# One set of list reads for both weight loads of an item, and down weights asked for five items ahead

**Trace summary.** One profiled execution on the slowest core, in us unless ns is written; L12 is line 12 of the kernel. 1 busy time (PEld: TensorE's weight loads), 2 busy tenths in 40 slices (PEclk: granted clock), 3 DMA queues, 4 the chain that ended last, 5 costly groups with the idle time before them and its releaser, 6 DMA issues.

```text
span 1078.3 us, 19159 instructions
## 1 busy us (share of the span) xinstructions
PE 1001.2 (93%) x5440; PEld 834.6 (77%) x5441; DVE 667.9 (62%) x998; ACT 539.6 (50%) x885; POOL 272.0 (25%) x186
## 2 busy tenths in 40 slices
PE   6999899999999869999999998799999998888886
PEld 5788799898898758888888876578778776667663
DVE  5655665566755567777777755466567655565555
ACT  5444666566665454555555525312455444454441
POOL 1200222122120133323332315200233322222220
PEclk9999999999999989999999999899999999999999
DMA  9100452332215041222121044105679788977885
GB/s 311 30 0 1 115 187 66 97 97 78 64 53 128 1 146 60 77 78 78 60 72 63 20 154 127 39 1 200 207 208 288 224 260 275 280 228 240 277 267 184
DMA packets 75278, 144.00 MB, mean 134 GB/s; under 512 B 13444, under 2 KB 40452, under 8 KB 74992
## 3 DMA queue, kind: packets, MB, share of 16 engines
q1 hardware_dynamic: 67392, 131.48, 37.4%
q0 software_dynamic: 7856, 12.16, 5.3%
HBM read 146.14 MB, written 14.02 MB: 149 GB/s over the span
## 4 chain that ended last, share of the span: by engine, by line
PE 55%; SPq 17%; issue 14%; DVE 5%; DMA 3%; ACT 3%; POOL 2%; DVEq 0%; POOLq 0%; ACTq 0%
PE ps L316 14%; PE ps L317 14%; PE ps L318 14%; SPq L852 10%; PE ps L677 6%; SPq L1022 2%; PE ps L881 2%; DMA w_raw<-in_w 2%; SPq L1025 2%; SPq L1026 1%; POOL wo_l L456 1%; PE ps L736 1%; PE ps L743 1%; PE ps L753 1%; PE ps L349 1%
## 5 line engine op out<-in xcount | busy, mean ns | idle before, releaser
L895 DVE TENSOR_TENSOR w_l<-w_raw,w_h 128x1408 fp32r<-128x1408 f32 x76 | 123.6, 1641 | 67.3 <-ACT w_h L891 61.8
L891 ACT ACTIVATE w_h<-w_raw 128x1408 fp32r (+1 forms) x76 | 103.0, 1374 | 85.2 <-DMA w_raw<-in_w 77.5
L316 PE MATMUL ps<-w_h,xeT_h 128*128 x288 | 100.7, 350 | 28.3 <-DVE w_l L895 28.0
L881 PE MATMUL ps<-w_and_lists,hT 128*128 (+3 forms) x264 | 121.4, 595 | 0.0
L699 POOL TENSOR_TENSOR lw_l<-lw_raw,lw_h 128x1024 fp32r<-128x1024 f32 x32 | 77.0, 2413 | 146.7 <-ACT lw_h L695 146.2
L997 POOL DMA_INDIRECT xe<-xn_scratch,take x37 | 39.4, 1065 | 255.7 <-DVE ob L964 177.2
L317 PE MATMUL ps<-w_l,xeT_h 128*128 x288 | 96.3, 334 | 0.0
L318 PE MATMUL ps<-w_h,xeT_l 128*128 x288 | 96.2, 334 | 0.0
L316 PEld LDWEIGHTS ps<-w_h,xeT_h 128*128 128x128 f32 x288 | 57.1, 198 | 35.0 <-issue 34.8
L881 PEld LDWEIGHTS ps<-w_and_lists,hT 128*128 128x128 f32 (+1 forms) x264 | 48.1, 190 | 43.8 <-issue 43.1
L316 PE MATMUL ps<-xT_hi,lw_h 128*128 128x512 f32 x192 | 77.4, 403 | 0.0
(11 more groups left out here) (306 smaller groups left out, 2590.5 us busy)
## 6 DMA issues: line engine op xcount, KB each, us to landing
w_raw<-in_w SPq DMA_DIRECT2D x78, 704.0 KB
w_and_lists<-in_w SPq DMA_DIRECT2D x38, 512.0 KB
w_and_lists<-in_w SPq DMA_DIRECT2D x38, 192.0 KB
rkB<-rk_scratch SPq DMA_DIRECT2D x56, 128.0 KB, 3.2
wq_raw<-in_Wq SPq DMA_DIRECT2D x8, 512.0 KB, 4.8
wo_raw<-in_Wo SPq DMA_DIRECT2D x16, 256.0 KB, 2.8
lw_raw<-in_kwT SPq DMA_DIRECT2D x8, 512.0 KB, 3.3
lw_raw<-in_qwT SPq DMA_DIRECT2D x8, 512.0 KB, 3.3
```

What stands on the lines that cost most here:

```text
L316: nc.tensor.matmul(out_ap, lh, rh, start=first, stop=False)
L881: m = e.matmul(ps[:, 6 + k, :], hT[r, k, c, :], w2_raw[r, slot(w), c, :], start=c == 0, stop=c == FC - 1)
L891: e.activation(w13_h[:, k, n, :, :], w13_raw[:, slot(raw), n, :, :], ACT.Copy).then_inc(w13_hi_s, 1)
L895: e.tensor_tensor(w13_l[:, k, n, :, :], w13_raw[:, slot(raw), n, :, :], w13_h[:, k, n, :, :], ALU.subtract).then_inc(w13_ready, 1)
```

**Timings so far.**

| | before |
|---|---|
| time, median of 3 runs | 1078.55 us (1078.08 to 1078.91) |
| profiled execution | 1080.13 us, span 1078.3 us |
| TensorE busy (matmul) | 1001.2 us, 93% of the span |
| VectorE, ScalarE, GpSimd busy | 667.9, 539.6, 272.0 us |
| granted TensorE clock, mean | 0.98 |
| HBM read and written | 146.14 MB, 14.02 MB, 149 GB/s over the span |
| SyncE waiting for a semaphore, 770 to 1078 us, largest entries | 10.6 us for the last sums, 3.2 us once for a down product (L1059) |
| ScalarE waiting for up weights to land, same stretch | 77.5 us in 43 waits |

**Computes.**

```python
def _moe(xf, gate_w, w1, w2, w3):
    ...
    h = jax.nn.silu(jnp.einsum('ecd,edi->eci', xb, w1)) * jnp.einsum('ecd,edi->eci', xb, w3)
    ob = jnp.einsum('eci,eid->ecd', h, w2).reshape(E * CAP, D)
    ...
    y_pairs = ob[buf_idx] * w_s[:, None]
    y = jnp.zeros((T, D), xf.dtype).at[t_s].add(y_pairs)
    return y
...
x = x + _L0_ffn_ref(_layernorm(x, axis=-1), L0_ffn_gate_w, L0_ffn_w1, L0_ffn_w2, L0_ffn_w3, ...)
```

**Patch.** SyncE reads an item's expert, its load condition, its raw slot and how long the slot is held in one helper, and passes the four values to both load helpers. In the loop a turn now asks for the up and the down weights of the same item, five ahead; before, the down weights were those of the item before it and read their own four values. The waits of each load are what they were for its item. Ahead of the loop the first values are read in groups, and the down weights of item 6 are asked for before the loop. The counts waited for at the end go up by one for the down loads.

```diff
--- before.py
+++ after.py
@@ -1032,13 +1032,18 @@
 
 
 
-        def ex_load_w13(e, m, k, before):
-
+        def ex_values(e, m):
+
+            static = isinstance(m, int) and m < 4
             ex, new = item_value(e, EXPERT, m, E - 1), item_value(e, LOADED, m)
-            static = isinstance(m, int) and m < 4
             raw, held = (m, 0) if static else (raw_slot(e, m), item_value(e, HELD, m, 3))
+            return ex, new, raw, held
+
+        def ex_load_w13(e, m, k, before, values):
+
+            ex, new, raw, held = values
             for n, w in enumerate((w1_r, w3_r)):
-                if not static:
+                if not isinstance(m, int) or m >= 4:
                     e.wait_ge(w13_ready, m * 2 + (held * 2 + (n - 3)))
                     e.sem_inc(acc_turn, 1)
                 elif m >= 2:
@@ -1046,19 +1051,18 @@
                 e.wait_ge(w13_in[k][n], before * 16)
                 load_w13(e, k, n, raw, w[bass.ds(ex, 1)].rearrange("e p c f -> p (e c) f"), cond=new)
 
-        def ex_load_w2(e, m, k, before):
-
-            ex, new = item_value(e, EXPERT, m, E - 1), item_value(e, LOADED, m)
-            w = m if isinstance(m, int) and m < 4 else raw_slot(e, m)
+        def ex_load_w2(e, m, k, before, values):
+
+            ex, new, raw, held = values
             if isinstance(m, int) and m < 2:
                 e.wait_ge(d_ps, TT * (m + 1))
             elif isinstance(m, int) and m < 4:
                 e.wait_ge(small_ps, PS_TOKENS)
             else:
-                e.wait_ge(d_ps, m + item_value(e, HELD, m, 3) + (NSH - 3))
+                e.wait_ge(d_ps, m + held + (NSH - 3))
                 e.sem_inc(acc_turn, 1)
             e.wait_ge(w2_in[k], before * 32)
-            load_w2(e, k, w, w2_r[bass.ds(ex, 1)].rearrange("e p c d -> p (e c) d"),
+            load_w2(e, k, raw, w2_r[bass.ds(ex, 1)].rearrange("e p c d -> p (e c) d"),
                     w2_t[bass.ds(ex, 1)].rearrange("e p d -> p (e d)"), cond=new)
 
         def last_turn(e):
@@ -1185,22 +1189,27 @@
             e.wait_ge(scratch_io, IO_SPARE)
             e.dma_start(xn_dram.ap()[0:T, :].rearrange("(t p) d -> p t d", p=P), xn_c[:, :, :]).then_inc(scratch_io, 16)
             last_i = last_turn(e)
-            ex_load_w13(e, 0, 0, 1)
-            ex_load_w13(e, 1, 1, 1)
-            ex_load_w2(e, 0, 0, 1)
+            values = [ex_values(e, m) for m in range(2)]
+            ex_load_w13(e, 0, 0, 1, values[0])
+            ex_load_w13(e, 1, 1, 1, values[1])
+            ex_load_w2(e, 0, 0, 1, values[0])
+            values += [ex_values(e, m) for m in range(2, 5)]
             for m in (2, 3, 4):
-                ex_load_w13(e, m, m % 2, m // 2 + 1)
+                ex_load_w13(e, m, m % 2, m // 2 + 1, values[m])
             for m in (1, 2, 3):
-                ex_load_w2(e, m, m % 2, m // 2 + 1)
-            for m in range(2):
-                ex_load_w13(e, m + 5, 1 - m, m + 3)
-                ex_load_w2(e, m + 4, m, 3)
+                ex_load_w2(e, m, m % 2, m // 2 + 1, values[m])
+            values += [ex_values(e, m) for m in range(5, 7)]
+            for m in (5, 6):
+                ex_load_w13(e, m, m % 2, m // 2 + 1, values[m])
+                ex_load_w2(e, m - 1, (m - 1) % 2, (m - 1) // 2 + 1, values[m - 1])
+            ex_load_w2(e, 6, 0, 4, values[6])
             with e.Fori(1, last_i - 1) as i:
                 for k in range(2):
-                    ex_load_w13(e, i * 2 + (k + 5), 1 - k, i + (k + 3))
-                    ex_load_w2(e, i * 2 + (k + 4), k, i + 3)
-            for k in range(2):
-                for s, n, uses in ((w13_in[k][0], 16, 3 - k), (w13_in[k][1], 16, 3 - k), (w2_in[k], 32, 2)):
+                    values = ex_values(e, i * 2 + (k + 5))
+                    ex_load_w13(e, i * 2 + (k + 5), 1 - k, i + (k + 3), values)
+                    ex_load_w2(e, i * 2 + (k + 5), 1 - k, i + (k + 3), values)
+            for k in range(2):
+                for s, n, uses in ((w13_in[k][0], 16, 3 - k), (w13_in[k][1], 16, 3 - k), (w2_in[k], 32, 3 - k)):
                     e.wait_ge(s, last_i * n + uses * n)
                     e.sem_inc(past_loads, 1)
             e.wait_ge(past_loads, 6)
```

**After the run.** The edit saved 3.6% of the run time.

| | before | after |
|---|---|---|
| time, median | 1078.79 us (8 runs, 1078.08 to 1081.57) | 1039.27 us (8 runs, 1037.62 to 1041.62) |
| span of the profiled execution | 1078.3 us | 1037.3 us |
| ratio after to before | | 0.9635, 95% interval 0.9622 to 0.9647 |

What follows compares the result with a forecast made beforehand. SyncE's list reads bound the loop at 9.08 us an item; then TensorE (7.2 us, at most 43 us saved), held by transfers and less lead to 8.2 us: 22.6 x 0.88 = 20 us saved, so 1058 us, range 1045 to 1070.

Steps and rivals of the forecast that it cites:

- SyncE sets the pace, and four reads are worth 2.55 us an item: Routed-expert loop: SyncE's weight-load turns of 9.08 us set the pace; dropping four of eight list reads gives about 6.5 us.
- TensorE then needs 7.2 us an item: Routed-expert loop: about 37 matmuls and transposes an item, at 257 in 50 us, take 7.2 us, 1.9 us less than before.
- Transfers and bursts hold an item at 8.2 us: Loop's weight loads: 7.5 us of transfers an item, in practice 7.8 to 8.2 with gaps and bursts; at 8.2, 20 us saved.
- The sum of the prediction: From 850 us to the last item: 22.6 items x 0.88 us saved at 8.2 us an item = 20 us.
- Transfers as a limit: Loop's DMA engines, 77 to 88% busy at the old pace: 0.83 x 9.08 = 7.5 us of transfers an item.
- The wait for a later down product ahead of the next up loads: SyncE's order: up loads have one item less of lead; at worst 9.3 us an item, 1084 us (slower: 0.04).
- The head and the tail stay: Before the loop, at most six early reads, hidden by TensorE's stock; the end after the last item stays.

**Why the forecast named the cause and missed the size.**

The main cause: before the change SyncE needed 9.08 us to issue the weight loads of one item, most of it reading the item's values from the list; TensorE needs 7.24 us for an item. With four of eight reads gone SyncE needs 6.27 us, and TensorE sets the pace. Putting the four reads back, with all else as changed, brought the time to 0.9966 of before (the changed kernel: 0.9635); taking out only two of eight, with the order of loads left as it was, gave 0.9614.

- *SyncE sets the pace, and four reads are worth 2.55 us an item: right, and near in size.* A turn was forecast at 6.5 us, and 6.27 us was measured. With the four reads put back in the new order a turn took 8.91 us, 2.64 us more. Where every second turn reused its values, it took 6.42 us against 8.73 us for the other, 2.31 us less.
- *TensorE then needs 7.2 us an item: right.* It was read from the one stretch of the profile before in which TensorE was fed from stock, 257 matmuls in 50 us. After, the down products mostly stand 7.24 us apart, and with 12 and 21% fewer weight bytes the items of the whole loop came 7.24 and 7.25 us apart.
- *Transfers and bursts hold an item at 8.2 us: wrong, and this is the step that failed.* The mean was 7.37 us (7.62 us in a second, slower execution that was profiled). The sum of the prediction with 7.37 us is 22.6 items x (9.08 - 7.37) = 38.6 us, against 39.5 us measured; with 8.2 us it gave 20 us. The term was put together from two guesses that both went one way. First, 0.83 busy x 9.08 us = 7.5 us of transfers an item was taken as a fixed cost. After, from 850 to 1000 us, it is 0.96 x 7.37 = 7.1 us, as the engines moved 316 GB/s at 96% busy (330 GB/s per full share) where they had moved 254 GB/s at 82% (309). Second, 0.3 to 0.7 us were added for gaps, but the engines stood idle only 4% of that stretch, about 0.3 us an item. Even the 7.5 us did not show in full, as the mean was 7.37 us.

```profile
850.00:1000.00 150.00, 130.13 (x608) 101.53 (x607) 84.42 (x114) 67.47 (x97) 43.79 (x33) 0.95 0.82 254
```

```profile
850.00:1000.00 150.00, 148.59 (x748) 116.96 (x747) 104.89 (x142) 84.47 (x120) 55.48 (x41) 1.00 0.96 316
```

  The first line is the kernel before, the second after (busy us with counts by engine, then clock, DMA share, GB/s).
- *Transfers as a limit: partly there.* From 907.70 to 946.82 us items came 7.82 us apart while ScalarE waited for each up weight to land. Two of the 34 items need no load, as their expert is loaded already (one chunk of 256 KB left out of each load took 8.39 MB off the execution, 32 loads). That this and the stock of loaded items kept it to one stretch is argued, not shown. With 12% fewer weight bytes the kernel took 0.9575 of before, with 21% fewer 0.9578, against 0.9629 for the changed kernel timed beside the latter. The whole price of transfers is thus some 5 to 6.5 us, where the forecast took back 22 us or so (22.6 x 0.96). The table "Specifications" of the Trainium skill, DMA: Bandwidth & Descriptors, puts the HBM limit per core at about 358 GB/s. The loop's mean of 316 GB/s over 150 us lies under that figure, but single slices of 3.75 us in it moved up to 385 GB/s, so the trace does not show it as a ceiling of this run.
- *The wait for a later down product ahead of the next up loads: real, and harmless.* SyncE stood 37.8 us in nine such waits, and TensorE waited 1.2 us for split weights in the whole loop. With six reads an item the new order (0.9632, 0.9615 to 0.9649) and the old (0.9614, 0.9591 to 0.9637) can't be told apart. With eight reads, where SyncE limits, the new order alone gained 0.34%; its turns are 8.91 us and not 9.08. That this is less register arithmetic for one item index in place of two is argued, not shown.
- *The head and the tail stay: nearly right.* The first up load of the routed items was issued at 755.79 us (756.51 before). From the last product of down weights (1023.65 us; 1063.39 before) to the end of the span it took 13.7 us, where it had taken 14.9.

An up-weight issue shows as 0.34 us on SyncE, but the chain of before has 5.59 us from the issue at 936.58 us to the landing that ScalarE waited for. The Trainium skill, Perfetto Trace Analysis, under "DMA Instruction — HWDGE (DVE, Sync)", says that the bar of such an instruction leaves out the movement of data; this trace agrees. From 855 to 1046 us of the kernel before, ScalarE started on the first up weight of an item 4.1 to 5.7 us after its issue, in every turn but one. So the 77.5 us in which it waited for transfers came mainly from issues that were late; after the change the two transfers in the chain landed 14.17 and 15.68 us after their issue, and ScalarE's waits were 27.6 us in all.

**What to carry to other kernels.**

An engine that shows no busy time can be the limit: look at the spacing of its issues over many turns, and at whether it ever waits for a semaphore. When the limit moves, take the next one's pace from a stretch of the same profile in which that engine was fed, and don't add an allowance for the third limit on top of its busy share at the slower pace. Here that share times the old period (7.5 us) was already over TensorE's 7.24 us, and the items still came at 7.37 us; the further 0.3 to 0.7 us for gaps had no row behind it. Price such a limit on the chip by loading fewer bytes.

**What was not expected of the hardware.**

- One read of a list value into a register costs SyncE about 0.64 us (2.55 us for four): 0.27 us for the load, the rest register work and gaps. One load took as long as 0.86 us. The runs that add or drop four reads put them at 2.3 to 2.6 us.
- The 16 DMA engines moved 330 GB/s per full share at 96% busy and 309 GB/s at 82%, so their share of busy time at a lower load overstated the cost of a byte by 7%.
- TensorE's granted clock was 0.95 in the mean from 850 to 1000 us of the kernel before, where it was busy for 130.13 of 150 us and idled between items, and 1.00 (the upper level, 2.4 GHz) in the same stretch after, where it was busy for 148.59 us.
